# Two heads' values as one 128-column product with unread halves, or as two 64-column products in the two halves of the partitions

## The chip, the cores and the metric

The kernel runs on one core of a Trainium2 chip. The metric is device time in microseconds (us) for one execution. Its median over three runs is 2349.32 us.

## What is computed

The program is a two-layer perceiver-like network on 16 sequences of 64 tokens with 256 channels. The change touches the last product of two of its six parts, the attention over a context of 1024 rows: stage 1 (L0_xattn, 16 heads of 64) and stage 4 (L1_xattn, 8 heads of 64). Cut to what matters:

```python
v = jnp.einsum('bsd,dhe->bshe', inputs_kv, Wv) + bv
ctx = jnp.einsum('bhqk,bkhd->bqhd', weights, v)
out = jnp.einsum('bqhd,hde->bqe', ctx, Wo) + bo
```

The kernel never forms v. It first averages the context rows with the attention weights, which gives u (256 channels) for each head and query, and then multiplies u by that head's 256x64 part of the value weights. In stage 1 the bias bv is added to the result.

## The kernel before, in words

Queries are 64 per sequence, so two heads, a pair, fill 128 columns: columns 0 to 63 are the first head's queries, 64 to 127 the second's. All is float32; a float32 matmul shows in the trace as two weight loads (LDWEIGHTS, PEld) and two matmuls (MATMUL, PE).

Stage 1 goes over 64 steps q: a tile t of two sequences (8 of them), a sequence b of the tile, and four steps of two pairs. Stage 4 goes over 8 tiles with 8 steps each, and its averages and values over 32 double steps s of two pairs.

For each step TensorE does, in program order, scores (L1718, in three float32r passes), projected queries of the next step (`project`, L1691), the average of the step before (`average`, L1745) into PSUM bank U, transposes of the first pair's weights (L1728), the next step's scores for its first pair, `values(q - 1)` (L1755), now and then the tile's output product (`outputs`, L1762), and the transposes of the second pair (L1728). Small products of other stages are put in between by hand, among them `query_dot_bias` (L1703), once per tile between an average and the transposes; its stationary operand has 64 columns. In stage 4 the order is keys (L1983), average (L2030), transposes (L2007 with 64 columns, then eight at L2009), scores (L1998, L2002), `values4` (L2039) in every second step, then another stage-5 product or `outputs4` (L2046).

VectorE copies the average from U to SBUF as u1 (L971); in stage 4 ScalarE does it, as u4 (L707). Then comes the product that the change touches. For each pair and each 128-channel half kk it multiplies a 128x128 block of the weights (both heads' 64 columns) with 128 columns of u (both heads' queries):

```python
1755 m = pe.matmul(U[:, pr * P:(pr + 1) * P], k.Wv1[:, kk, pair * P:(pair + 1) * P],
1756               k.u1[:, kk, pr * P:(pr + 1) * P], start=kk == 0, stop=kk == KD - 1)
```

Of the 128x128 result, only the block of head 0's weights with head 0's queries and the block of head 1's with head 1's are wanted. VectorE's `values` (L981 in stage 1, L1383 in stage 4) picks them with two instructions of 64 partitions x 128 elements, one for each half of the partitions, and each raises v1_at (v4_at) by one. TensorE waits for v1_at (v4_at) before the next average writes U again and before `outputs`, which follows right behind `values` at the end of each tile.

Of the kernel before, what the change touches and what calls it, by code (L numbers as in the profile page):

```python
# [11 lines left out]
ALU = mybir.AluOpType  # L12
AX = mybir.AxisListType

P = 128
B, S, D = 16, 64, 256
T = B * S // P
BT = P // S
KD = D // P
# [232 lines left out]
def bank(k, n):  # L252
    return k.banks[n // 2][:, (n % 2) * BANK:(n % 2 + 1) * BANK]
# [599 lines left out]
def vector_program(dve, k):  # L853
# [24 lines left out]
    QP, U = bank(k, 6), bank(k, 7)  # L878
# [94 lines left out]
    def values(q):  # L973
        t, b, s = q // 8, q // 4 % 2, q % 4
        dve.wait_ge(k.p1_OB, q + 1)
        if t:
            dve.wait_ge(k.p1_out, t)
        for h in range(2):
            r = slice(h * S, (h + 1) * S)
            bias = k.bv1[r, 2 * s:2 * s + 2].unsqueeze(2).broadcast_to([S, 2, S])  # L980
            dve.tensor_tensor(k.attn1[r, 2 * s:2 * s + 2, b * S:(b + 1) * S],  # L981
                              U[r, 0:2 * P].rearrange("p (r n) -> p r n", r=2)[:, :, r], bias,
                              ALU.add).then_inc(k.v1_at, 1)

    def variance(t):
        dve.bn_stats(k.st6[:, t, :], k.x[:, t, :]).then_inc(own.sem, 1)
# [242 lines left out]
    for t in range(T):  # L1229
        for n in range(8):  # L1230
            q = 8 * t + n
# [67 lines left out]
            if q:  # L1299
                values(q - 1)  # L1300
# [75 lines left out]
    def values4(s):  # L1376
        t, b, first = s // 4, s // 2 % 2, 2 * (s % 2)
        dve.wait_ge(k.p4_V, s + 1)
        if t:
            dve.wait_ge(k.p4_out, t)  # L1380
        for h in range(2):
            r = slice(h * S, (h + 1) * S)
            dve.tensor_copy(k.attn4[r, first:first + 2, b * S:(b + 1) * S],  # L1383
                            U[r, 0:2 * P].rearrange("p (r n) -> p r n", r=2)[:, :, r]).then_inc(k.v4_at, 1)

    def outputs4(t):
        dve.wait_ge(k.p4_out, t + 1)
# [57 lines left out]

    averaged(8 * T - 1)
    values(8 * T - 1)
    dve.wait_ge(k.d_w4, 5 * 16)
    queries4(0, bank(k, 0))
# [7 lines left out]
    for t in range(T):  # L1457
        for n in range(8):
            q, b, m_ = 8 * t + n, 2 * t + n // 4, n % 4
# [67 lines left out]
            if q >= 3 and n % 2 == 1:  # L1527
                values4(q // 2 - 1)
            if t and n == 1:
                outputs4(t - 1)  # L1530
            if t == 0 and n == 7:
                rows_normed(k.xs3[:, :], T - 1, 2)
    outputs5(T - 2)
    values4(4 * T - 1)
    outputs4(T - 1)
    moments5(T - 1)
# [12 lines left out]
    for i in range(T // U2):  # L1549
        for u in range(U2):  # L1550
            t = U2 * i + u
# [6 lines left out]
        for u in range(U2):  # L1558
            t = U2 * i + u
# [50 lines left out]
    for half in range(2):  # L1610
        cols = slice(half * BANK, (half + 1) * BANK)
        for t in range(T):
            m = dve.tensor_scalar(k.select[:, t, cols], k.iota6[:, cols], k.slot[:, t:t + 1], None, ALU.is_equal)
        m.then_inc(k.v6_slots, 1)
    for t in range(T):
        m = dve.tensor_scalar(k.diag6[:, t, :], k.ident[:, :], k.slot[:, t:t + 1], None, ALU.mult)
# [36 lines left out]
def tensor_program(pe, k):  # L1653
# [12 lines left out]
    QP, U, TP = bank(k, 6), bank(k, 7), (bank(k, 4), bank(k, 5))  # L1666
# [66 lines left out]
    def average(q):  # L1733
        b = q // 4 % 2
        pe.wait_ge(k.v1_PTlow, 2 * (2 * q + 2))
        if q:
            pe.wait_ge(k.v1_at, 2 * q)
        if q % 8 == 0 and q:
            pe.wait_ge(k.v1_y, q // 8)
        if q % 4 == 0:  # L1740
            pe.wait_ge(k.g1_rows, 4 * (q // 4) + 4)
        for kk in range(KD):
            for c in range(KC):
                for a, p in PASSES:
                    m = pe.matmul(U[:, kk * 2 * P:(kk + 1) * 2 * P], k.ctx_hl[b][a][:, c, kk * P:(kk + 1) * P],  # L1745
                                  k.probT1[p][:, c, :], start=c == 0 and a + p == 0, stop=c == KC - 1 and a == 1)
        m.then_inc(k.p1_PV, 1)

    def values(q):
        s = q % 4  # L1750
        pe.wait_ge(k.v1_u, q + 1)
        for pr in range(2):
            pair = 2 * s + pr
            for kk in range(KD):
                m = pe.matmul(U[:, pr * P:(pr + 1) * P], k.Wv1[:, kk, pair * P:(pair + 1) * P],  # L1755
                              k.u1[:, kk, pr * P:(pr + 1) * P], start=kk == 0, stop=kk == KD - 1)
        m.then_inc(k.p1_OB, 1)

    def outputs(t):
        pe.wait_ge(k.v1_at, 2 * (8 * t + 8))  # L1760
        for mm in range(M1):
            m = pe.matmul(U[:, 0:D], k.attn1[:, mm, :], k.Wo1[:, mm, :], start=mm == 0, stop=mm == M1 - 1)  # L1762
        m.then_inc(k.p1_out, 1)
# [92 lines left out]
    for t in range(T):  # L1856
        for n in range(8):
            q = 8 * t + n
# [34 lines left out]
            if q:  # L1893
                average(q - 1)
# [39 lines left out]
            if q:  # L1934
                values(q - 1)
            if t and n == 0:
                outputs(t - 1)
# [75 lines left out]
    def average4(s, kk):  # L2013
        t, b = s // 4, s // 2
        if kk == 0:
            pe.wait_ge(k.v4_PT, 2 * (2 * s + 2))
            pe.wait_ge(k.a4_PT, 2 * s + 2)
            if s:
                pe.wait_ge(k.v4_at, 2 * s)
            if s % 4 == 0:  # L2020
                pe.wait_ge(k.v4_lat, t + 1)
                if t:
                    pe.wait_ge(k.v4_x, t)
        if kk == 1:
            pe.wait_ge(k.a4_u, 2 * s + 1)
        if s % 2 == 0 and kk == 0:
            pe.wait_ge(k.v4_rows, 2 * b + 2)
        for c in range(KC + 1):
            src = k.ctx_buf[b % 2][:, c, kk * P:(kk + 1) * P] if c < KC else k.lat4[t % 2][:, b % 2, kk * P:(kk + 1) * P]
            m = pe.matmul(U[:, kk * 2 * P:(kk + 1) * 2 * P], src, k.probT4[s % 2][:, c, :], start=c == 0, stop=c == KC)  # L2030
        m.then_inc(k.p4_A, 1)

    def values4(s):
        first = 2 * (s % 2)
        pe.wait_ge(k.a4_u, 2 * s + 2)
        for pr in range(2):
            pair = first + pr
            for kk in range(KD):
                m = pe.matmul(U[:, pr * P:(pr + 1) * P], k.w_v4[:, kk, pair * P:(pair + 1) * P],  # L2039
                              k.u4[:, kk, pr * P:(pr + 1) * P], start=kk == 0, stop=kk == KD - 1)  # L2040
        m.then_inc(k.p4_V, 1)

    def outputs4(t):
        pe.wait_ge(k.v4_at, 2 * (4 * t + 4))
        for m_ in range(M4):
            m = pe.matmul(U[:, 0:D], k.attn4[:, m_, :], k.w_o4[:, m_, :], start=m_ == 0, stop=m_ == M4 - 1)  # L2046
        m.then_inc(k.p4_out, 1)
# [52 lines left out]
    def outputs5(t):  # L2100
# [4 lines left out]
        m.then_inc(k.p5_out, 1)  # L2105

    average(8 * T - 1)
    values(8 * T - 1)
    pe.wait_ge(k.d_w4, 5 * 16)
    pe.wait_ge(k.a1_exp, 2 * 8 * T - 1)  # L2110
    queries4(0, bank(k, 0))
    pe.wait_ge(k.a1_exp, 2 * 8 * T)
    key_bias(bank(k, 3))
    latent_keys(0, bank(k, 2))
    outputs(T - 1)
    pe.wait_ge(k.a4_qkl, 1)
    pe.wait_ge(k.v4_const, 1)
# [5 lines left out]
    for t in range(T):  # L2123
        for n in range(8):
            q, b = 8 * t + n, 2 * t + n // 4
# [72 lines left out]
            if q >= 2:  # L2198
                average4(q // 2 - 1, n % 2)
# [20 lines left out]
            if q >= 3 and n % 2 == 1:  # L2220
                values4(q // 2 - 1)
            if t and n == 1:
                outputs4(t - 1)
    pe.wait_ge(k.v4_PT, 2 * 8 * T)
    pe.wait_ge(k.a4_PT, 8 * T)
    averages5(T - 2)
    average4(4 * T - 1, 0)
    average4(4 * T - 1, 1)
    outputs5(T - 2)
    values4(4 * T - 1)  # L2230
    outputs4(T - 1)
    pe.wait_ge(k.v5_x, T - 1)
    latents5(T - 1, TP[0])
# [18 lines left out]
    for i in range(T // U2):  # L2252
        for u in range(U2):
            t = U2 * i + u
            pe.wait_ge(k.v_xs, 16 + t + 1)
            flipped(bank(k, 2 * u), k.xn[:, t, :]).then_inc(k.p_xT, 1)
        for u in range(U2):
            t = U2 * i + u
# [3 lines left out]
            for kk in range(KD):  # L2262
                m = pe.matmul(bank(k, 2 * u + 1)[:, 0:E], k.xT6[u][:, kk, :], k.w_r6[:, kk, :], start=kk == 0,
                              stop=kk == KD - 1)
# [6 lines left out]
    for half in range(2):  # L2271
        pe.wait_ge(k.v6_slots, half + 1)
        for kk in range(KD):
            for t in range(T):
                for a in range(2):
                    m = pe.matmul(bank(k, 4 + 2 * kk + half), k.xn_hl[a][:, t, kk * P:(kk + 1) * P],
                                  k.select[:, t, half * BANK:(half + 1) * BANK], start=t == 0 and a == 0,
                                  stop=t == T - 1 and a == 1)
            m.then_inc(k.p6_xe, 1)
    pe.wait_ge(k.v6_slots, 3)  # L2280
    for half in range(2):
        m = pe.matmul(bank(k, 2 + half), k.ones[:, :], k.diag6[:, 4 * half:4 * half + 4, :], start=True, stop=True)
# [20 lines left out]
    for n in range(E):  # L2303
# [7 lines left out]
        for f in range(F // P):  # L2311
            m = pe.matmul(bank(k, 4 + n % 2)[:, 0:D], k.hT6[n % 2][:, f, :], k.w2_ring[n % RING][:, f, :],
                          start=f == 0, stop=f == F // P - 1)
# [3 lines left out]
    for t in range(T):  # L2317
        if t >= 4:
            pe.wait_ge(k.v6_x, t - 3)
        for e in range(E):  # L2320
            for a in range(2):
                m = pe.matmul(bank(k, 2 * (t % 4))[:, 0:D], k.select[:, e, t * P:(t + 1) * P], k.ye_hl[a][:, e, :],
                              start=e == 0 and a == 0, stop=e == E - 1 and a == 1)
# [72 lines left out]
```

## Time and profile before

| | |
|---|---|
| median of 3 runs | 2349.32 us (2348.18 to 2355.18) |
| time of the profiled execution | 2351.53 us |
| its span, first to last instruction | 2350.0 us |
| instructions | 34246 |
| busy share: TensorE matmul, weight load, VectorE, ScalarE, GpSimd | 95%, 81%, 65%, 35%, 26% |
| mean granted TensorE clock | 0.977 of full |

The profile is one execution. PE is TensorE's matmuls and PEld its weight loads, which overlap them. A matmul's record runs from its start to its last result, so neighbouring records overlap, and the distance between starts, or between ends, is the cost of one in a stream. "Chain" is the chain of work that ended last, followed back from the end.

### The profile page before, as it was taken

The numbers are of one execution on the slowest core, as the hardware profiler recorded it, in microseconds if no ns is written. First come the engines' busy times: TensorE is split into PE (matmuls) and PEld (weight loads), VectorE is DVE, ScalarE is ACT, GpSimd is POOL, SyncE is SP. The second block draws the span as 40 slices with busy tenths as digits, with TensorE's granted clock in tenths as the row PEclk, the third lists the DMA queues.
The fourth block names the chain that finished last, engine by engine and source line by source line (L and its number), as shares of the span: only waits on it lengthen the run. The fifth ranks groups of instructions, "written<-read, shape, count | busy, mean of one in ns | idle before, by whom it ended". The sixth has DMA issues, their size and how long they took to land.

```text
span 2350.0 us, 34246 instructions
## 1 busy us (share of the span) xinstructions
PE 2234.7 (95%) x13420; PEld 1900.1 (81%) x13420; DVE 1532.1 (65%) x3106; ACT 822.8 (35%) x1448; POOL 606.0 (26%) x500
## 2 busy tenths in 40 slices
PE   6999999999999999999989999999999999998679
PEld 5988989889898998998857777777777777777468
DVE  6877667677676767768676666666766666654242
ACT  2334343344434434344333333332433333332210
POOL 5334222343132433123232322222222222200000
PEclk8999999999999999999989999999999999999679
DMA  6110101110101100102231212122222221210413
GB/s 216 37 37 19 37 19 37 37 37 19 37 19 37 37 28 28 35 21 90 62 112 54 72 54 78 58 67 59 64 72 72 72 72 54 72 37 18 147 55 132
DMA packets 95775, 135.64 MB, mean 58 GB/s; under 512 B 7360, under 2 KB 81024, under 8 KB 95616
## 3 DMA queue, kind: packets, MB, share of 16 engines
q1 hardware_dynamic: 95040, 132.91, 17.9%
q8 instruction: 108, 1.77, 0.3%
q10 hardware_dynamic: 576, 0.54, 0.1%
q14 instruction: 51, 0.42, 0.1%
HBM read 132.26 MB, written 1.18 MB: 57 GB/s over the span
## 4 chain that ended last, share of the span: by engine, by line
PE 85%; DVE 10%; ACT 2%; issue 2%; ACTq 0%; DVEq 0%
PE bank L1745 14%; PE bank L1718 13%; PE bank L2030 10%; PE bank L1998 9%; PE bank L1983 6%; PE bank L1728 4%; PE bank L2056 3%; PE bank L2009 2%; PE bank L1691 2%; PE bank L1755 2%; PE bank L2079 1%; PE bank L2104 1%; PE bank L2071 1%; PE bank L1762 1%; PE bank L2298 1%
## 5 line engine op out<-in xcount | busy, mean ns | idle before, releaser
L573 ACT ACTIVATE probT_high<-bank 128x512 fp32r<-128x512 f32 x256 | 139.2, 596 | 461.3 <-PE bank L1728 461.3
L1745 PE MATMUL bank<-probT_high,ctx_high 128*128 128x256 f32 x1024 | 296.5, 290 | 1.6 <-DVE probT_low L964 1.6
L1745 PE MATMUL bank<-probT_high,ctx_low 128*128 128x256 f32 x1024 | 288.8, 282 | 0.0
L1745 PE MATMUL bank<-probT_low,ctx_high 128*128 128x256 f32 x1024 | 288.7, 282 | 0.0
L436 POOL TENSOR_TENSOR ctx_high<-ctx_raw,ones 128x512 fp32r<-128x512 f32 x64 | 72.9, 1138 | 714.5 <-DVE stats_c L882 714.5
L2030 PE MATMUL bank<-probT,ctx_buf 128*128 128x256 f32 x1024 | 236.6, 385 | 4.9 <-issue 2.9
L1998 PE MATMUL bank<-kcs,q_bd 128*128 128x512 f32 x512 | 232.4, 597 | 1.4 <-DVE kcs L1345 1.4
L2030 PEld LDWEIGHTS bank<-probT,ctx_buf 128*128 128x128 f32 x1024 | 193.7, 192 | 38.9 <-issue 6.4
L503 POOL TENSOR_TENSOR ctxT_low<-xn,ctxT_high 128x512 fp32r<-128x512 f32 x64 | 86.6, 1384 | 521.0 <-ACT ctxT_high L674 521.0
L1718 PE MATMUL bank<-ctxT_high,qp_high 128*128 128x512 f32 x512 | 213.3, 417 | 5.2 <-DVE qp_low L910 5.2
L944 DVE TENSOR_REDUCE mx<-bank 128x1 f32<-128x1024 f32 x128 | 156.3, 1221 | 76.0 <-PE bank L1718 75.5
L1718 PE MATMUL bank<-ctxT_high,qp_low 128*128 128x512 f32 x512 | 201.7, 394 | 0.0
L1345 DVE SCALAR_TENSOR_TENSOR kcs<-bank,kbias,rope 128x512 f32<-128x512 f32 x256 | 179.6, 743 | 33.9 <-PE bank L1983 33.1
L1718 PE MATMUL bank<-ctxT_low,qp_high 128*128 128x512 f32 x512 | 201.0, 393 | 0.0
L1745 PEld LDWEIGHTS bank<-probT_high,ctx_high 128*128 128x128 f32 x1024 | 193.7, 189 | 3.5 <-DVE probT_low L964 1.8
L1745 PEld LDWEIGHTS bank<-probT_low,ctx_high 128*128 128x128 f32 x1024 | 193.7, 189 | 1.7 <-issue 1.7
L1745 PEld LDWEIGHTS bank<-probT_high,ctx_low 128*128 128x128 f32 x1024 | 193.4, 189 | 0.0
L697 ACT ACTIVATE prob<-bank,few 128x1024 f32<-128x1024 f32 x64 | 71.4, 1115 | 331.3 <-DVE few L1355 331.3
L964 DVE TENSOR_TENSOR probT_low<-bank,probT_high 128x512 fp32r<-128x512 f32 x256 | 164.6, 685 | 33.5 <-ACT probT_high L573 32.2
L1998 PEld LDWEIGHTS bank<-kcs,q_bd 128*128 128x128 f32 x512 | 93.2, 192 | 94.9 <-issue 94.7
L565 ACT ACTIVATE prob<-bank,nb 128x1024 f32<-128x1024 f32 x128 | 143.1, 1118 | 69.5 <-DVE nb L951 69.1
L1728 PE MATMUL bank<-ident,prob 128*128 128x128 f32 x1024 | 134.3, 274 | 6.3 <-DVE qp_low L910 4.4
(321 smaller groups left out, 4580.4 us busy)
## 6 DMA issues: line engine op xcount, KB each, us to landing
ctxT_raw<-in_ctx_T SPq DMA_DIRECT2D x16, 1024.0 KB, 4.9
ctx_raw<-in_ctx SPq DMA_DIRECT2D x16, 1024.0 KB, 5.6
xn<-in_ctx_T SPq DMA_DIRECT2D x16, 1024.0 KB, 5.0
big<-stats_rows SPq DMA_DIRECT2D x64, 256.0 KB, 5.8
ctx_buf<-in_ctx SPq DMA_DIRECT2D x16, 1024.0 KB, 5.5
big<-in_L_attn_Wq SPq DMA_DIRECT2D x8, 1024.0 KB, 5.0
big<-in_L_attn_Wpost SPq DMA_DIRECT2D x8, 1024.0 KB, 5.4
big<-in_L_ffn_W SPq DMA_DIRECT2D x8, 1024.0 KB, 8.1
```

The lines of the kernel that those rows point to most:

```text
L503: pool.tensor_tensor(k.ctxT_hl4[1][:, kk, cols], k.stage4[:, kk, cols], k.ctxT_hl4[0][:, kk, cols], ALU.subtract).then_inc(k.g_cT, 1)
L565: act.activation(k.prob1[pr][:, :], k.banks[pr][:, :], ACT.Exp, bias=k.nb1[pr][:, 0:1], scale=SCALE1, accum_out=k.rs1[pr][:, 0:1]).then_in ...
L573: act.activation(k.probT1[0][:, hf * 4:(hf + 1) * 4, pr * P:(pr + 1) * P], TP[hf].rearrange("p (c q) -> p c q", c=4), ACT.Copy).then_inc(k ...
L944: dve.tensor_reduce(k.mx1[pr][:, :], k.banks[pr][:, :], AX.X, ALU.max).then_inc(own.sem, 1)
L964: dve.tensor_tensor(k.probT1[1][at], TP[hf].rearrange("p (c q) -> p c q", c=4), k.probT1[0][at], ALU.subtract).then_inc(k.v1_PTlow, 1)
L1345: m = dve.scalar_tensor_tensor(k.kcs4[:, part, cols], KPS[:, cols], k.kbias4[:, m_:m_ + 1], k.rope4[:, part, cols], ALU.add, ALU.mult)
L1718: m = pe.matmul(k.banks[pr][:, cols], k.qp1[q % 2][a][:, kk, pr * P:(pr + 1) * P], k.ctxT_hl[b][c][:, kk, cols], start=kk == 0 and a + c == 0,
L1728: m = pe.transpose(TP[c // 4][:, (c % 4) * P:(c % 4 + 1) * P], k.prob1[pr][:, c * P:(c + 1) * P], ident[:, :])
L1745: m = pe.matmul(U[:, kk * 2 * P:(kk + 1) * 2 * P], k.ctx_hl[b][a][:, c, kk * P:(kk + 1) * P], k.probT1[p][:, c, :], start=c == 0 and a + p ...
L1983: m = pe.matmul(KPS[:, cols], k.w_k4_hl[w][:, kk, m_ * P:(m_ + 1) * P], k.ctxT_hl4[c][:, kk, cols], start=kk == 0 and w + c == 0, stop=kk ...
L1998: pe.matmul(SPS[:, cols], k.q_bd4[:, part, m_, b % 2, :], k.kcs4[:, part, cols], start=part == 0, stop=part == 1)
L2030: m = pe.matmul(U[:, kk * 2 * P:(kk + 1) * 2 * P], src, k.probT4[s % 2][:, c, :], start=c == 0, stop=c == KC)
```

## The change

The product is made per head. Each 64-column half of the weights is loaded on its own and multiplied by that head's 64 columns of u; head 0 is written to partitions 0 to 63 of U, head 1 to partitions 64 to 127, both in the same 64 columns. VectorE then needs one instruction of 128 partitions x 128 elements in place of two, and the counts of v1_at and v4_at are halved in the waits.

```diff
@@ vector_program, values (stage 1)
-        for h in range(2):
-            r = slice(h * S, (h + 1) * S)
-            bias = k.bv1[r, 2 * s:2 * s + 2].unsqueeze(2).broadcast_to([S, 2, S])
-            dve.tensor_tensor(k.attn1[r, 2 * s:2 * s + 2, b * S:(b + 1) * S],
-                              U[r, 0:2 * P].rearrange("p (r n) -> p r n", r=2)[:, :, r], bias,
-                              ALU.add).then_inc(k.v1_at, 1)
+        bias = k.bv1[:, 2 * s:2 * s + 2].unsqueeze(2).broadcast_to([P, 2, S])
+        dve.tensor_tensor(k.attn1[:, 2 * s:2 * s + 2, b * S:(b + 1) * S],
+                          U[:, 0:2 * S].rearrange("p (r n) -> p r n", r=2), bias, ALU.add).then_inc(k.v1_at, 1)
@@ vector_program, values4 (stage 4)
-        for h in range(2):
-            r = slice(h * S, (h + 1) * S)
-            dve.tensor_copy(k.attn4[r, first:first + 2, b * S:(b + 1) * S],
-                            U[r, 0:2 * P].rearrange("p (r n) -> p r n", r=2)[:, :, r]).then_inc(k.v4_at, 1)
+        dve.tensor_copy(k.attn4[:, first:first + 2, b * S:(b + 1) * S],
+                        U[:, 0:2 * S].rearrange("p (r n) -> p r n", r=2)).then_inc(k.v4_at, 1)
@@ tensor_program, average and outputs; average4 and outputs4 likewise
-            pe.wait_ge(k.v1_at, 2 * q)
+            pe.wait_ge(k.v1_at, q)
...
-        pe.wait_ge(k.v1_at, 2 * (8 * t + 8))
+        pe.wait_ge(k.v1_at, 8 * t + 8)
@@ tensor_program, values (stage 1); values4 likewise with w_v4 and u4
         for pr in range(2):
-            pair = 2 * s + pr
             for kk in range(KD):
-                m = pe.matmul(U[:, pr * P:(pr + 1) * P], k.Wv1[:, kk, pair * P:(pair + 1) * P],
-                              k.u1[:, kk, pr * P:(pr + 1) * P], start=kk == 0, stop=kk == KD - 1)
+                for h in range(2):
+                    at = (2 * s + pr) * P + h * S
+                    m = pe.matmul(U[h * S:(h + 1) * S, pr * S:(pr + 1) * S], k.Wv1[:, kk, at:at + S],
+                                  k.u1[:, kk, pr * P + h * S:pr * P + (h + 1) * S], start=kk == 0, stop=kk == KD - 1)
         m.then_inc(k.p1_OB, 1)
```

## Rows read from the trace of the kernel before

**Rows 1.** The page, busy time of each engine

```profile
PE 2234.7 (95%) x13420; PEld 1900.1 (81%) x13420; DVE 1532.1 (65%) x3106; ACT 822.8 (35%) x1448; POOL 606.0 (26%) x500
```

**Rows 2.** Windows: busy time in stage 1 and stage 4 (PE, PEld, DVE, ACT, POOL)

```profile
40.00:1160.00 1120.00, 1096.92 (x7602) 1004.75 (x7602) 797.62 (x1632) 454.42 (x735) 335.10 (x283) 1.00 0.11 35
...
1300.00:2140.00 840.00, 829.74 (x4239) 641.87 (x4237) 553.96 (x1078) 284.21 (x562) 198.86 (x151) 1.00 0.21 63
```

**Rows 3.** The chain's shares by line, of 40 to 1160 us and 1160 to 2170 us

```profile
by line: PE bank L1745 29.2%; PE bank L1718 27.9%; PE bank L1728 8.6%; PE bank L1691 4.5%; PE bank L1755 3.4%; PE bank L1762 2.3%; PE bank L1680 2.2%; DVE mx L944 2.2%; PE bank L1801 2.1%; DVE probT_low L964 1.5%; issue 1.4%; PE bank L1779 
...
by line: PE bank L2030 24.1%; PE bank L1998 19.9%; PE bank L1983 14.5%; PE bank L2009 5.4%; PE bank L2056 5.0%; PE bank L2039 2.5%; DVE ctx_buf L1168 2.5%; PE bank L2079 2.5%; PE bank L2071 2.4%; PE bank L2104 2.4%; issue 1.8%; PE bank L204
```

**Rows 4.** Groups by shape: the two value products (busy us, mean ns)

```profile
L1755 PE MATMUL bank<-u,big 128*128 128x128 f32 x512 | 67.6, 275 | 1.3 <-DVE u L971 1.3
L2039 PE MATMUL bank<-u,w_v 128*128 128x128 f32 x256 | 35.4, 281 | 0.0
```

**Rows 5.** The chain in order of time: start us, length us, what

```profile
507.44 0.87 PE bank L1728 x8
...
523.07 0.57 PE bank L1703 x8
523.64 1.02 PE bank L1728 x8
...
527.42 0.89 PE bank L1755 x8
...
1660.37 3.52 PE bank L2096 x32
```

**Rows 6.** Timeline around L1703, matmuls and loads: start us, us, what

```profile
100.84 0.28 PE L1745 MATMUL bank<-probT_high,ctx_low 128*128 128x256 f32 x1
101.05 0.64 PE L1703 MATMUL bank<-wqbk,xT 128*64 128x16 f32 x8
101.61 0.33 PE L1728 MATMUL bank<-ident,prob 128*128 128x128 f32 x1
...
100.72 0.19 PEld L1745 LDWEIGHTS bank<-probT_high,ctx_low 128*128 128x128 f32 x1
101.04 0.54 PEld L1703 LDWEIGHTS bank<-wqbk,xT 128*64 128x64 f32 x8
```

**Rows 7.** Line L1703 alone: loads, min/median/max ns of one

```profile
L1703 PEld LDWEIGHTS bank<-wqbk,xT x64: 132/138/227, 20.9 to 951.1; 128*64 128x64 f32 x64
```

**Rows 8.** Timeline of stage 4 around the 64-column transpose L2007, matmuls

```profile
1259.32 0.59 PE L2030 MATMUL bank<-probT,lat 128*128 128x256 f32 x2
1259.75 0.27 PE L2007 MATMUL bank<-ident,prob 128*64 128x128 f32 x1
1259.86 0.93 PE L2009 MATMUL bank<-ident,prob 128*128 128x128 f32 x7
```

**Rows 9.** VectorE groups by shape: the pick at L981, and copies at two partition counts

```profile
L981 DVE TENSOR_TENSOR attn<-bank,bv 64x128 f32<-64x128 f32 x128 | 36.8, 288 | 3.3 <-PE bank L1755 1.3
...
L1416 DVE COPY vbd<-bank 64x256 f32<-64x256 f32 x32 | 13.4, 417 | 27.1 <-PE bank L2071 26.7
...
L875 DVE COPY oT<-bank 128x256 f32<-128x256 f32 x8 | 3.3, 414 | 0.0
```

**Rows 10.** Timeline at the end of a tile (idle before, releaser), and the waits in stage 4

```profile
598.16 0.61 DVE L981 TENSOR_TENSOR attn<-bank,bv 64x128 f32<-64x128 f32 x2
...
598.83 0.48 PE L1762 MATMUL bank<-big,attn 128*128 128x256 f32 x1 [1.40 <-DVE attn L981]
...
PE bank L2046 <- DVE attn L1383: 4.9, 7, 0.7
```

**Rows 11.** Timeline: TensorE's idle time after three stretches that VectorE or ScalarE set

```profile
492.94 0.52 PE L1728 MATMUL bank<-ident,prob 128*128 128x128 f32 x3 [0.20 <-DVE probT_low L964]
...
556.90 0.41 PE L1659 MATMUL bank<-ident,xs 128*128 128x128 f32 x2 [0.74 <-DVE xs L872]
...
1419.64 3.72 PE L2030 MATMUL bank<-probT,ctx_buf 128*128 128x256 f32 x16 [0.42 <-ACT sm L760]
```

More of the change, by code:

```diff
@@ L2018, in average4 @@
             if s:
-                pe.wait_ge(k.v4_at, 2 * s)
+                pe.wait_ge(k.v4_at, s)
             if s % 4 == 0:
@@ L2036, in values4 @@
         for pr in range(2):
-            pair = first + pr
             for kk in range(KD):
-                m = pe.matmul(U[:, pr * P:(pr + 1) * P], k.w_v4[:, kk, pair * P:(pair + 1) * P],
-                              k.u4[:, kk, pr * P:(pr + 1) * P], start=kk == 0, stop=kk == KD - 1)
+                for h in range(2):
+                    at = (first + pr) * P + h * S
+                    m = pe.matmul(U[h * S:(h + 1) * S, pr * S:(pr + 1) * S], k.w_v4[:, kk, at:at + S],
+                                  k.u4[:, kk, pr * P + h * S:pr * P + (h + 1) * S], start=kk == 0, stop=kk == KD - 1)
         m.then_inc(k.p4_V, 1)
     def outputs4(t):
-        pe.wait_ge(k.v4_at, 2 * (4 * t + 4))
+        pe.wait_ge(k.v4_at, 4 * t + 4)
         for m_ in range(M4):
```

## The prediction

> **What bounds the kernel now.** I read the busy shares first, then the windows by stage, then the chain, then the timeline at the few places where TensorE handles 64 columns. TensorE is busy 95% of the span, VectorE 65% [rows 1]. In stage 1 TensorE is busy 1096.92 of 1120 us, in stage 4 829.74 of 840, at the full granted clock (1.00, the 2.4 GHz level) in both [rows 2]; it leaves 1 to 2% to be won by anything but less TensorE work. The chain says the same: its largest entries are TensorE lines, and the two value products are on it with 3.4% of 1120 us and 2.5% of 1010 us [rows 3].
>
> A block of values is 4 matmuls, 8 records, and takes 0.89 us on the chain, 0.111 us a record [rows 5]. There are 512 / 8 = 64 blocks in stage 1 and 256 / 8 = 32 in stage 4 [rows 4]. The chain's 38.1 us in stage 1 are 38.1 / 0.89 = 43 blocks; its 25.3 us in stage 4 are, at about 0.95 us each there (the first record starts behind a short product), 27 blocks. So 70 of 96 blocks set the end directly.
>
> **The change, part by part.**
>
> *Record count and pace.* A block becomes 8 matmuls, 16 records, each with a load of 64 columns and 64 moving columns. What is a record's price? L2096 streams only 64 columns against 128-column loads and still takes 3.52 / 32 = 0.110 us a record [rows 5]: there the load sets the pace. L1703 loads 64 columns: its 8 loads lie within 0.54 us, and one is recorded at 0.13 to 0.14 us [rows 6, 7], so (0.54 - 0.13) / 7 = 0.058 us a record. Moving 64 columns costs no more than half of 0.111, so the load sets the pace at 0.058. 16 x 0.058 = 0.93 us against 0.89: +0.04 us. Halving the multiplied area buys nothing, since a load costs by its columns and 8 loads of 128 become 16 of 64. The bounds: 0.93, no overlap between the halves of the array, and 0.47, both halves wholly at once (a rival below); I take 0.93, as both L2096 and L1703 go at the pace of their loads.
>
> *Going to a half-width array and back.* L1703 is the only ordinary matmul with 64 output partitions here, and its surroundings look different. A load normally starts as soon as the matmul before starts. L1703's first load starts at 101.04, 0.20 us after the last L1745 matmul (100.84), and the first load and matmul behind it (L1728, 101.61) also come late [rows 6]. Priced on the chain: L1703 with the eight transposes behind it takes 0.57 + 1.02 = 1.59 us; without interruption it would be 8 x 0.058 + 0.87 = 1.33 us, 0.87 being the eight transposes elsewhere [rows 5]. Going in and coming out cost 0.26 us together. It looks as if TensorE lets all results out before it changes width. A value block's last matmul streams 64 columns where L1703's streams 16, so the way out is 48 x 0.111 / 128 = 0.04 us longer: 0.30 us. Its bounds are 0 (L1703's delay belongs to something else) and 0.30 at each of the block's 8 matmuls. I take 0.30 once per block, from the nearest row.
>
> A rule bears on this. The Trainium skill, TensorEngine Tiling (Array Packing), Key Properties, says that a change of tiling mode drains TensorE while a change of tile inside a mode does not; by that rule a block pays once, as I take it, and not at each change from one half to the other.
>
> *TensorE in all.* +0.04 + 0.30 = +0.34 us a block; 70 blocks on the chain: +23.8 us. The other 26 lie in stretches that VectorE or ScalarE end. In stage 1 three of a tile's eight blocks are such, 7 tiles: one before a wait that ends TensorE's idle of 0.20 us (0.34 - 0.20 = 0.14, x 7 = +1.0 us), one in a stretch that ends with 0.74 us idle, which swallows 0.34, and one before L1762, where TensorE waits 1.40 us [rows 10, 11]. There the block ends at about 597.4 while VectorE reaches the pick at 598.16, so 0.34 is hidden too. In stage 4 five blocks lie ahead of idle times of up to 0.42 us; nothing.
>
> *VectorE.* Two picks of 0.288 us become one. A copy of 256 elements takes 417 ns on 64 partitions and 414 ns on 128 [rows 9], so one pick stays 0.29 us, and 96 x 0.29 = 28 us of VectorE's busy time go. Nearly all of it lies beside TensorE work and is worth nothing. It counts where `outputs` waits for the second pick: 16 times, 0.29 plus 0.03 us between them, 0.61 becoming 0.29 [rows 10]: -5.1 us. It also counts once in each of the seven VectorE stretches of stage 1 that hold both picks: -0.3 x 7 = -2.1 us. In stage 4's four like stretches TensorE's 0.34 and VectorE's -0.3 use up the 0.42 us, so I count nothing.
>
> *Waits.* The halved counts name the same moments; `average` waits for a pick that is long done. No DMA, no other engine's work is moved, and 96 x 8 = 768 more matmul and as many more load records go through TensorE's queue, whose rate at L1703, 0.058 us a pair, is the one used.
>
> *Sum.* 23.8 + 1.0 - 5.1 - 2.1 = +17.6 us, against the profiled execution's own 2351.5 us: 2369. That execution was 2.2 us above the median of the runs, so the forecast is 2349.3 + 17.6 = 2367 us. Its own range: if the switch costs half (0.15), 70 x 0.19 - 7.2 = +6, 2355; if all 96 blocks pay 0.34 and only the 16 outputs gain, 32.6 - 5.1 = +27.5, 2377, and 0.05 us more a block makes 2382.
>
> **The rivals.**
>
> *The halves overlap, and it gets faster.* The two heads use different columns of the array. If the load and matmul of one half run beside those of the other, a block takes 8 x 0.058 + 0.30 = 0.77 us, -0.12 us; 70 x -0.12 - 7.2 = -15.6 us, 2334 us. It decides from the point where overlap saves more than the 0.34 us. For it: nothing in the trace forbids it. Against: at L1703 and L2096 the loads alone set the pace [rows 5, 6], and loads would have to run two at a time. The Trainium skill's same page and section says that different tiles can do LdWeights and Matmul in parallel; by that rule the time would be this rival's. L1703 stays in one half, so no row here tests it.
>
> *Serial, but no price for the switch.* Then +0.04 x 70 - 7.2 = -4.4 us, 2345 us, no measurable change. For it: L2007 has 64 columns and disturbs nothing; matmul starts there go 1259.75, 1259.86 without a hole [rows 8]. Against: L2007 is a transpose and L1703 is not, and the new products are like L1703. The Trainium skill, TensorEngine Tiling, Restrictions, lists column tiling as excluding float32 transposes, which would make L2007 a full-width instruction; the undisturbed rows agree.
>
> *Both*: overlap and no switch price. 0.47 against 0.89: 70 x -0.42 - 7.2 = -37 us, 2312.
>
> *Each change of half pays.* Seven more changes a block; at L1703's way in or out, half of 0.30 = 0.15 each: 1.05 us a block, and hardly any idle to hide it: +1.39 x 90 - 5 = +120 us, 2469.
>
> **How the numbers follow.** Forecast 0.62; overlap with switch 0.14; serial without switch 0.12; both 0.05; each change pays 0.07. The kernel's measurement tells a change of about 0.3% (7 us) from none. Slower: 0.62 less 0.03 for its lower tail, plus 0.07 = 0.66. No change: 0.12 + 0.03 = 0.15. Faster: 0.14 + 0.05 = 0.19. The range reaches from the overlap case to the forecast's upper end, 2332 to 2382; it leaves out 0.05, 0.07 and tails of some 0.07. The forecast's own range is 2355 to 2382.
>
> **What the profile after would show.** PE records rise by 768. Value blocks of 16 records: about 0.058 us between starts if loads are serial, 0.03 if halves overlap. First load of a block late behind the last score matmul, by about 0.1 us after that one's stream ends; the transposes behind it at about 1.0 us in place of 0.87. VectorE: 64 and 32 picks at about 290 ns, the wait before L1762 shorter by 0.3. I am wrong if the first load of a block starts with the matmul before it, or if starts inside a block alternate between two paces.

## The result, and the profile after

The changed kernel takes 2327.45 us (2325.43 to 2332.48, 4 runs) against 2351.03 us for the kernel before on the same chip (4 runs): ratio 0.9902, 95% interval 0.9877 to 0.9926. It is 1% faster, where the forecast was 0.75% slower, and lies below the stated range.

Of the page after, the busy times, against [rows 1]:

```profile
span 2331.2 us, 35686 instructions
...
PE 2218.0 (95%) x14188; PEld 1860.8 (80%) x14188; DVE 1501.8 (64%) x3010; ACT 824.2 (35%) x1448; POOL 606.5 (26%) x500
```

768 more matmul records, 96 picks fewer, as foreseen; yet TensorE is 17 us less busy, not more. The spans differ by 2350.0 - 2331.2 = 18.8 us. The starts of the tiles' output products tell where: stage 1's last one comes at 1152.7 in place of 1162.1 (-9.4 us), stage 4 lasts 994.0 in place of 1003.5 us from there (-9.5), and the rest is the same, 184.5 and 184.4. Another execution of the changed kernel has 1154.5, 989.7 and 184.7, so such a split holds to a few us only; the distance from one output product to the next in the middle of a stage is the same in both (141.31 us in stage 1, 122.00 in stage 4), and the text goes by it below.

The chain in order of time, one step of stage 1 (L1713 are the scores, L1752 the values, L1723 the transposes):

```profile
130.55 0.87 PE bank L1723 x8
131.42 2.76 PE bank L1713 x12
134.18 0.62 PE bank L1752 x16
134.79 1.02 PE bank L1723 x8
```

Against [rows 5], the block's 0.89 us have become 0.62, and the transposes behind it 1.02 in place of 0.87; these 0.15 us are the way out. Block and transposes: 0.89 + 0.87 = 1.76 before, 0.62 + 1.02 = 1.64 after, -0.12 us. Where stage 5's averages (L2094, L2096 before) stand behind the block in place of transposes, the way out costs 0.19:

```profile
1524.65 0.61 PE bank L2037 x16
1525.26 3.71 PE bank L2094 x32
```

(3.71 against 3.52 in [rows 5].) The timeline of the block at 134 us, matmuls and then loads:

```profile
133.79 0.39 PE L1713 MATMUL bank<-ctxT_high,qp_low 128*128 128x512 f32 x1
134.11 0.69 PE L1752 MATMUL bank<-u,big 128*64 128x64 f32 x16
...
134.11 0.55 PEld L1752 LDWEIGHTS bank<-u,big 128*64 128x64 f32 x16 [0.35 <-issue]
134.72 0.31 PEld L1723 LDWEIGHTS bank<-ident,prob 128*128 128x128 f32 x3
```

Two things are to be seen. The first load starts 0.32 us after the last score matmul (133.79), although a load normally starts with it. Score matmuls follow each other at 0.23 us (133.56, 133.79), so the block begins 0.09 us late. With the first step of 107 ns in place of 58 (below) that is the way in, 0.14 us. And 16 loads lie within 0.55 us, where sixteen at 0.058 would need 0.93. Read one by one, the matmuls of this block start at these times from the first, in ns:

```
0 7 | 107 114 | 165 172 | 224 230 | 282 289 | 340 347 | 399 405 | 457 464
```

They go in pairs 7 ns apart, and from pair to pair it is 58 ns (107 after the first): the pace of one 64-column record alone at L1703. Read with the order of the program, the first of a pair is the lower half's and the second the upper half's. Each half goes at that pace and both go at once.

VectorE's single pick takes as long as each of the two did [rows 9]:

```profile
L979 DVE TENSOR_TENSOR attn<-bank,bv 128x128 f32<-128x128 f32 x64 | 18.4, 287 | 0.8 <-PE bank L1752 0.8
L1378 DVE COPY attn<-bank 128x128 f32<-128x128 f32 x32 | 9.2, 289 | 24.0 <-PE bank L2037 24.0
```

The wait before a tile's output product in stage 1 is hardly shorter than the 1.40 us of [rows 10]:

```profile
593.60 1.78 PE L1759 MATMUL bank<-big,attn 128*128 128x256 f32 x7 [1.35 <-DVE attn L979]
```

VectorE is done sooner by a pick, but the block ahead ends sooner as well, so TensorE waits from an earlier moment.

### The profile page after: what moved, and what is told of

The parts are those of the page before. It is cut to its first block, busy times and chain, and to the rows that moved or that the text cites. A ratio compares the mean times of both kernels' runs of the same rounds, so it can differ in the third digit from the quotient of the medians.

```text
span 2331.2 us, 35686 instructions
## 1 busy us (share of the span) xinstructions
PE 2218.0 (95%) x14188; PEld 1860.8 (80%) x14188; DVE 1501.8 (64%) x3010; ACT 824.2 (35%) x1448; POOL 606.5 (26%) x500
## 3 DMA queue, kind: packets, MB, share of 16 engines
q8 instruction: 114, 1.87, 0.3%
## 4 chain that ended last, share of the span: by engine, by line
PE 89%; DVE 7%; ACT 2%; issue 2%; ACTq 0%; DVEq 0%
PE bank L1713 14%; PE bank L1740 14%; PE bank L2027 10%; PE bank L1995 9%; PE bank L1980 7%; PE bank L1723 4%; PE bank L2054 3%; PE bank L2006 2%; PE bank L1686 2%; PE bank L2094 1%; PE bank L2077 1%; PE bank L2102 1%; PE bank L2069 1%; PE bank L1752 1%; PE bank L1759 1%
## 5 line engine op out<-in xcount | busy, mean ns | idle before, releaser
L1713 PE MATMUL bank<-ctxT_high,qp_high 128*128 128x512 f32 x512 | 213.5, 417 | 5.2 <-DVE qp_low L910 5.2
L1713 PE MATMUL bank<-ctxT_high,qp_low 128*128 128x512 f32 x512 | 201.9, 394 | 0.0
L1713 PE MATMUL bank<-ctxT_low,qp_high 128*128 128x512 f32 x512 | 201.0, 393 | 0.0
L1723 PE MATMUL bank<-ident,prob 128*128 128x128 f32 x1024 | 135.7, 276 | 8.3 <-DVE probT_low L964 4.7
```

Of the source, the lines that this page charges most:

```text
L1713: m = pe.matmul(k.banks[pr][:, cols], k.qp1[q % 2][a][:, kk, pr * P:(pr + 1) * P], k.ctxT_hl[b][c][:, kk, cols], start=kk == 0 and a + c == 0,
L1723: m = pe.transpose(TP[c // 4][:, (c % 4) * P:(c % 4 + 1) * P], k.prob1[pr][:, c * P:(c + 1) * P], ident[:, :])
```

## The experiments

A block's products go to the two halves of the array, that is of its output partitions: head 0 to the lower half (0 to 63), head 1 to the upper. Theory A: the products of the two halves overlap, loads and matmuls, and a block pays once for the change of width. Its rivals: B, the gain is VectorE's; C, narrow records go in pairs whatever they write; D, the delays around a block belong to its semaphore wait. The ratios are to the kernel before. Where the texts on record say "a pair each 0.052 us", 0.052 is the time from a pair's second to the next pair's first; from pair to pair it is 0.058.

**The changed kernel again.** No edit.

> The kernel with the change, unaltered, as the measure for the other runs of this chip. In its profile a block of 16 value records starts in pairs 0.007 us apart, one pair each 0.052 us, where the forecast had 0.058 us for each record. Theory A (two halves of the array work at once, loads and matmuls, and the change of width costs about 0.3 us a block): ratio to before 0.990 to 0.993. Theory B (the gain is VectorE's, from 96 picks fewer): the same ratio here; the next run tells them apart.

Measured: 2329.34 us, ratio 0.9913 (0.9898 to 0.9928). "Against the changed kernel" below means against this ratio; a difference of 0.001 between two ratios is 2.35 us.

**Two picks.** TensorE's products as changed, VectorE as before:

```diff
-        bias = k.bv1[:, 2 * s:2 * s + 2]...
-        dve.tensor_tensor(k.attn1[:, ...], U[:, 0:2 * S]..., bias, ALU.add).then_inc(k.v1_at, 1)
+        for h in range(2):
+            r = slice(h * S, (h + 1) * S)
+            dve.tensor_tensor(k.attn1[r, ...], U[r, 0:2 * S]..., bias, ALU.add).then_inc(k.v1_at, 1)
```

> TensorE's part of the change alone: 64-column products in both halves, but VectorE picks with two instructions of 64 partitions as before. Theory A: TensorE's blocks stay at 8 pairs of 0.052 us; of the 18.8 us that the profiled spans differ, some 9 to 11 us are TensorE's (0.13 us a block in 75 to 85 blocks), so the span is 7 to 10 us longer than with one pick, ratio to before about 0.995 to 0.997. Theory B: nearly all of the gain is gone, ratio 0.999 to 1.001.

Measured: 2342.08 us, ratio 0.996 (0.9949 to 0.9972). So TensorE's part alone is worth 0.4%, some 9 us, and the second pick's removal 0.996 - 0.9913 = 0.0047, some 11 us (7 to 15 by the two intervals). Both theories have half: B falls as the whole cause, and A alone isn't the whole either. From one output product to the next (a mean of six), stage 1's tiles take 142.57 us before, 142.08 with two picks, 141.31 with one; stage 4's take 123.50, 122.95 and 122.00. TensorE's part is -0.5 us a tile in both stages, the second pick's -0.77 and -0.95. In stage 4 TensorE's waits, of two picks, from 1197 to 2130 us (L2031 is the average, L2048 the output product):

```profile
PE bank L2048 <- DVE attn L1382: 5.0, 7, 0.7
PE bank L2031 <- ACT sm L760: 3.0, 5, 0.9
PE bank L1819 <- issue: 2.5, 1, 2.5
PE bank L2008 <- ACT kl L689: 1.3, 1, 1.3
PE bank L2008 <- DVE xT L875: 1.2, 1, 1.2
```

and of the changed kernel, from 1197 to 2120 us:

```profile
PE bank L2044 <- DVE attn L1378: 2.8, 7, 0.4
PE bank L2004 <- ACT kl L689: 2.2, 1, 2.2
PE bank L1815 <- issue: 1.9, 1, 1.9
PE bank L2004 <- DVE xT L875: 0.2, 1, 0.2
```

The wait of the average for ScalarE's exponentials [rows 11] is gone with the second pick, though the pick isn't ScalarE's: it stood on VectorE just ahead of the row maximum that those exponentials need. The chain of the kernel before shows the order (L1352 is the row maximum):

```profile
1413.72 0.29 DVE attn L1383
1414.02 0.03 issue
1414.05 1.23 DVE few L1352
```

**Heads apart.** All of head 0, then all of head 1:

```diff
-        for pr in range(2):
-            for kk in range(KD):
-                for h in range(2):
+        for h in range(2):
+            for pr in range(2):
+                for kk in range(KD):
```

> Same products, other order: all four of head 0 (8 records in the lower half), then all four of head 1. Theory A with records taken in program order: only neighbours in different halves can overlap, so a block is 16 records of about 0.055 us less one, some 0.88 us, against 8 x 0.052 = 0.41 us: +0.47 us a block, +35 to +45 us, ratio to before about 1.006 to 1.010, as the prediction had it (+17.6 us). If TensorE looks far ahead and takes head 1's work while head 0's runs: no change against the changed kernel. Rival C (64-column records cost half a pair each whatever the half, so the order does not matter): no change either; then only products in one half would tell.

Measured: 2351.06 us, ratio 0.9994 (0.9985 to 1.0004). The same work in another order loses 0.8% against the changed kernel, some 19 us, so C falls: the order of the halves counts. The chain, where the block is 0.90 us in place of 0.62:

```profile
133.91 1.82 PE bank L1713 x8
135.74 0.90 PE bank L1752 x16
136.64 1.02 PE bank L1723 x8
```

The matmul starts of this block, in ns:

```
0 107 165 223 282 | 287 340 395 398 453 457 | 512 570 628 687 745
```

Five records go alone, six in the middle at twice the rate, five alone again. The records don't name their half, but their times fall into two streams of eight, each with a first step of about 107 ns and 58 from then on, as in the changed kernel: 0, 107, 165, 223, 282, 340, 398, 457 and 287, 395, 453, 512, 570, 628, 687, 745. Read so, the upper half's first record, which comes ninth in the program, starts just after the lower half's fifth, with three of the lower half's still to come. So the expected strict order was wrong too: TensorE looks some records ahead, not the whole block. The loss was +0.28 us a block, where +0.47 was expected.

**Heads by group.** Order pair, head, channel half: four records in each half by turns:

```diff
-            for kk in range(KD):
-                for h in range(2):
+            for h in range(2):
+                for kk in range(KD):
```

> Order pair, head, channel half: four records in the lower half, then four in the upper, and so on. Theory A in strict order: of 16 records only those at the 3 borders between heads overlap, so about 13 slots of 0.055 us, 0.7 us a block against 0.41: +0.3 us, +22 to +28 us against the changed kernel, ratio to before about 1.000 to 1.003. With a window that reaches some records ahead: between 0 and +0.3 us a block. Rival C: no change against the changed kernel, 0.990 to 0.993.

Measured: 2331.86 us, ratio 0.992 (0.9906 to 0.9934), the same as the changed kernel within the measurement; the chain has 0.66 us a block:

```profile
134.77 0.66 PE bank L1752 x16
135.43 1.02 PE bank L1723 x8
```

Its matmuls start at, in ns:

```
0 14 107 120 165 179 224 237 282 295 340 395 399 454 457 512
```

The first ten go in pairs 14 ns apart, the last six in steps of 55 and 4 ns, so that one half runs 55 ns behind the other. Four in a row are within the reach of that look ahead: +0.04 us, not the +0.3 of strict order. C isn't tested by this one; the run before and the next decide it.

**Same half.** In stage 4 alone, both heads into partitions 0 to 63 (in different columns of U), order as in the run before, and two picks there:

```diff
-                    m = pe.matmul(U[h * S:(h + 1) * S, pr * S:(pr + 1) * S], k.w_v4[:, kk, at:at + S],
+                    m = pe.matmul(U[0:S, (2 * h + pr) * S:(2 * h + pr + 1) * S], k.w_v4[:, kk, at:at + S],
```

> Stage 4 alone: the 64-column products of both heads all go to partitions 0 to 63 of U, in the order pair, head, channel half, and VectorE picks with two instructions that move head 1's part to the upper partitions. Theory A (different halves of the array work at once): no overlap left, 16 records 0.058 us apart, a block of about 1.08 us on the chain (0.20 to the first end and 15 x 0.058) against 0.66 with the same order in two halves, 32 x 0.41 = +13 us at most, some +10 us, and +5 us for the second pick. Rival C (narrow records go in pairs wherever they write): block stays at 0.62 to 0.66 us and only VectorE's part is lost, +5 us. Stage 1 is unchanged in both.

Measured: 2348.48 us, ratio 0.9986 (0.9976 to 0.9995), +15 us against heads by group, in which the second pick has its part (+5 had been expected of it, +10 of the block). The chain in stage 4:

```profile
1344.61 0.17 PE bank L2000 x2
1344.77 1.07 PE bank L2038 x16
```

1.07 us, as A had it, against 0.66 for the same loads, moving columns and order in two halves. The records start 58 ns apart (106 after the first), none in pairs. Order and moving columns are those of the run before, so neither the order nor the accumulation in the same bank explains the pairs, and C is refuted: what overlaps is what lies in different halves.

**A full-width product amid the block, and ahead of it.** Both do the same extra work, one unread product of 128 weight columns and 64 moving columns, in both stages:

```diff
         for pr in range(2):
+            if pr:
+                pe.matmul(U[:, D:D + S], k.Wv1[:, 0, 0:P], k.u1[:, 0, 0:S], start=True, stop=True)
```

The second kernel has the line ahead of the loop.

> The changed kernel with one more full-width product (128 weight columns, 64 moving) into unused columns of U between the two pairs of each block; its result is read by nobody. It costs its own 2 records and, if each change of width is paid, one way out and one way in more. Theory A: 0.2 us own plus 0.3 us, +0.45 to +0.55 us a block, +35 to +48 us in time. Rival D (the delays around a block belong to the semaphore wait of the block's first load, not to the width): +0.2 us a block, +12 to +19 us.

> The same extra product, but ahead of the block, where TensorE is at full width anyhow: no more changes of width. Theory A: +0.11 to +0.2 us a block, +8 to +18 us, so 25 to 30 us less than with the product in the middle. Rival D: the same as with the product in the middle.

Measured: amid 2368.54 us, ratio 1.0073 (1.0053 to 1.0092); ahead 2345.51 us, ratio 0.9975 (0.9965 to 0.9985). The chain of the first, then of the second:

```profile
121.82 0.38 PE bank L1754 x8
122.20 0.36 PE bank L1750 x2
122.57 0.38 PE bank L1754 x8
```

```profile
120.70 0.17 PE bank L1748 x2
120.87 0.62 PE bank L1753 x16
```

0.38 + 0.36 + 0.38 = 1.12 us against 0.17 + 0.62 = 0.79: one way out and one way in more cost 0.33 us a block, 0.19 at the product (0.36 against 0.17) and 0.14 in the block. In time it is 0.0098 x 2351 = 23 us, where 25 to 30 had been expected. That is 70 blocks at 0.33; the two intervals allow 54 to 86. No semaphore wait stands in the middle of the block, so D falls. The price is paid where the width changes.

**Stage 5's averages in halves.** The same idea for a product whose result is wanted whole: 128-column load, 64 moving columns. Each head's 64 output columns are loaded alone, with the same moving operand:

```diff
-                m = pe.matmul(TP[pair // 4][:, at:at + S], k.vbd5[:, pair, b, :, :], k.smT5[:, pair, b * S:(b + 1) * S],
-                              start=True, stop=True)
+                for h in range(2):
+                    m = pe.matmul(TP[pair // 4][h * S:(h + 1) * S, at:at + S], k.vbd5[:, pair, b, h, :],
+                                  k.smT5[:, pair, b * S:(b + 1) * S], start=True, stop=True)
```

> The changed kernel, and stage 5's averages (128-column loads, 64 moving columns, 0.110 us a record set by the load) split by output partitions in the same way: each 128-column load becomes one of 64 for each half, with the same moving operand. Theory A: 32 pairs of 0.052 to 0.058 us in place of 32 records of 0.110, 3.5 us a tile becomes about 1.8; where the block stands right behind a value block no more changes of width. 8 tiles, of which four lie in stretches that VectorE and ScalarE nearly set: -6 to -12 us against the changed kernel, ratio to before 0.986 to 0.989. Rival C gives the same here. If a load in one half holds up the other when both read the same moving columns: no gain or a loss of 1 to 3 us.

Measured: 2319.6 us, ratio 0.9858 (0.9842 to 0.9873), -13 us against the changed kernel. Where it follows a value block the averages take 1.87 us from last result to last result (3.71 before the edit; the line below counts from their first start), so a shared moving operand doesn't hinder:

```profile
1402.62 2.04 PE L2095 MATMUL bank<-smT,vbd 128*64 128x64 f32 x64
```

Little of that shows in steady tiles, 121.9 us from output product to output product in place of 122.0. TensorE's waits now read

```profile
PE bank L2027 <- ACT sm L760: 8.2, 6, 1.7
```

that is, the chain through VectorE and ScalarE sets the same stretches again. Some 8 us come at the end, where nothing covers the last tile (the rest after the last output product of stage 4 takes 176.5 us in place of 184.5). There the granted clock is partly at its lower level (1.2 GHz), 0.65 of full as the mean of the first 90 us of the changed kernel's rest. The chain of the changed kernel, then that after the edit:

```profile
2187.07 7.07 PE bank L2094 x32
...
2195.31 6.27 PE bank L2102 x16
```

```profile
2180.80 3.69 PE bank L2095 x64
...
2185.66 3.73 PE bank L2103 x16
```

Of the 8 us, the halved product gives 3.4, both times at the lower level. The product behind it gives 2.5, since it now falls into the higher level, and 2.1 come ahead of the halved product; neither is work that the edit touches, so more than half of this gain isn't shown to be the halves'.

**Stage 2's averages too**, in the same manner (68 moving columns), and **joined**, which has both and where the 8 records of the small 64-column product are moved behind the value block of their step, on VectorE likewise:

```diff
-            if n == 4 and t < T - 1:
-                query_dot_bias(t + 1)
...
             if q:
                 values(q - 1)
+            if n == 4 and t < T - 1:
+                query_dot_bias(t + 1)
```

> On top of stage 5's averages, stage 2's averages (128-column loads, 68 moving columns, 16 records at 0.110 us) are split by output partitions too. They stand alone between full-width products, so each block pays its own change of width. Theory A: 1.74 us becomes 16 pairs of about 0.057 us plus 0.3 us, some 1.25 us, in 7 tiles of stage 1: -3 to -4 us, ratio to before about 0.984 to 0.985. If loads and 68 moving columns do not fit a pair in 0.06 us, or the change of width costs more here: no gain.

> On top of that, the small 64-column product at the start of a tile's fifth step (query_dot_bias, 8 records in one half) is moved behind the value block of its step, on TensorE and VectorE, so that two 64-column groups share one change of width. Theory A: in 7 tiles of stage 1 one way in and one way out fewer, 0.3 us each: the group takes 0.47 us in place of 0.57 and the transposes that stood behind it 0.87 in place of 1.02, about -2 us, less than this measurement can tell (ratio 0.983 to 0.985); the profile decides. Rival D (delays belong to the semaphore waits): both groups keep their delays, no change.

Measured: 2318.23 us, ratio 0.9866 (0.9852 to 0.9881), and 2314.85 us, ratio 0.9858 (0.9841 to 0.9874). The first is a little above what had been expected. Timing can't tell these two, or either from the run before. The chains can. Stage 2's averages are 1.10 us in place of 1.74, with 0.14 more for the product behind them:

```profile
246.01 1.10 PE bank L1816 x32
247.11 5.89 PE bank L1740 x48
```

The fifth step of a tile apart, and joined:

```profile
517.91 0.57 PE bank L1698 x8
518.47 1.02 PE bank L1723 x8
519.50 2.76 PE bank L1713 x12
522.26 0.61 PE bank L1752 x16
522.88 1.02 PE bank L1723 x8
```

```profile
517.38 0.87 PE bank L1723 x8
518.25 2.75 PE bank L1713 x12
521.01 0.61 PE bank L1752 x16
521.62 0.42 PE bank L1698 x8
522.04 1.02 PE bank L1723 x8
```

Without the scores, 3.22 us against 2.92: one change of width fewer, -0.30 us, in every tile but the last (140.8 and 140.5 us from output product to output product). A tile has saved 0.5 + 0.3 us, about 6 us in all in seven tiles. The last three kernels are faster than the changed one, and their intervals don't meet its.

## Why the prediction was wrong, point by point

*What bounds the kernel, and the blocks on the chain.* Right as far as it can be told. The chain of the kernel before holds 43 and 27 blocks, as read. That of the changed kernel holds 48 and 30. The 23 us of the full-width product amid the block fit both numbers, within 54 to 86.

*Record count and pace.* This is the step that failed: "The bounds: 0.93, no overlap between the halves of the array, and 0.47, both halves wholly at once (a rival below); I take 0.93, as both L2096 and L1703 go at the pace of their loads." The pace of a load, 0.058 us, was right and the conclusion was not. L1703 keeps to one half and L2096 takes both at once; neither says what two loads in different halves do. 16 x 0.058 = 0.93 should have been 8 x 0.058 = 0.47. That is 0.46 us a block, 32 us in 70 blocks, and it turns the sign. The sign that the forecast had named for itself came true: the starts inside a block alternate between two paces, 7 and 51 ns. The Trainium skill's rule on the same point (TensorEngine Tiling (Array Packing), Key Properties: different tiles can execute LdWeights and Matmul in parallel) was quoted with the rival, and the pairs 7 ns apart agree with it. The Trainium skill, TensorE: Matmul & The Clock Gate, Part 3 (Packing small matmuls), says of loads that they overlap matmuls in flight only where the row groups differ. Here both halves use the same 128 rows, and yet each half's loads, 58 ns apart, ran beside the other half's loads and matmuls, so the measurement decides against that sentence.

*Going to a half-width array and back.* Right, in place and in size: 0.30 us a block was taken; the changed kernel pays 0.62 - 0.47 = 0.15 in the block and 0.15 behind it, 0.33 is what one more change costs amid a block, 0.30 what joining saves. The forecast's rule that only a change of width pays and a change of half doesn't is also what the pairs show.

*VectorE.* -7.2 us was taken, about 11 is measured (7 to 15, so the times alone can't tell; the tiles can). In stage 1 it is 0.77 us a tile where 0.62 had been counted (0.32 at the outputs and 0.3 in the stretch). In stage 4 it is 0.95 us where 0.32 had been counted, and the larger miss is the sentence there, "so I count nothing". The idle time of 0.42 us at the average was the recorded part of a stall; the average behind it took 4.15 us on the chain where most others take 3.88. In the changed kernel the idle time is gone, and 4.15 us stands once, in the last tile. The wait before L1762, which was to be shorter by 0.3, is 1.35 us in place of 1.40.

*The rivals.* The first, overlap with a price for the switch, is what happened: 0.77 us a block, measured 0.62 + 0.15; -8.4 us for TensorE, measured about -9. Its 2334 us is 0.3% above the result, and some 4 us of the difference are VectorE's term. It had a chance of 0.14 for want of a row, while two rows that didn't bear on it were counted against it. *Serial without a price*, *both* and *each change of half pays* are excluded by the chains above: block and way out are 0.77 us, where they had 0.93, 0.47 and over 2.

## What to carry to other kernels

The float32 products here with 64 moving columns go at the pace of their weight load, 0.110 us a record. Split such a product by output partitions into two of 64 weight columns, one for each half, and issue the halves by turns; it took about half the time here (3.71 us became 1.87), and 0.3 us is to be paid once for going in and out, so such groups belong side by side. Whether the kernel gets faster by as much depends on the chain. When a cost is read from rows of the trace, ask what those rows hold fixed: a pace seen in one half of a unit is no bound on two halves. And a small instruction on an engine that is seldom the bound costs time wherever it stands ahead of a result that a third engine waits for.

## What the runs showed of the hardware that had not been expected

- Weight loads of 64 columns in different halves of the array run at the same time, 7 ns apart, each half at 58 ns a record; in one half they don't (58 ns from start to start, 1.07 us a block against 0.66 in the same order).
- TensorE seems to take records out of program order over a short reach, as read from their times (they don't name their half): with four in a row in one half the first ten go in pairs 14 ns apart and the block takes 0.66 us; with eight in a row five go alone first, and it takes 0.90.
- Going from full to half width and back costs 0.30 to 0.33 us at the higher clock level, whether or not a semaphore wait stands there.
